# Graph network on one core: who builds the one-hots of the first two layers' sums, and how the gather's index columns are copied

### What does this kernel compute?

```python
def gat_conv(h, src, dst, fc_w, attn_l, attn_r, bias, heads, out_feats):
    feat = (h @ fc_w.T).reshape(n, heads, out_feats)
    el = jnp.sum(feat * attn_l, axis=-1)
    er = jnp.sum(feat * attn_r, axis=-1)
    e = jax.nn.leaky_relu(el[src] + er[dst], 0.2)
    m = jax.ops.segment_max(e, dst, num_segments=n)
    ex = jnp.exp(e - m[dst])
    ssum = jax.ops.segment_sum(ex, dst, num_segments=n)
    a = ex / ssum[dst]
    rst = jax.ops.segment_sum(feat[src] * a[..., None], dst, num_segments=n)
    return rst + bias.reshape(heads, out_feats)
...
h0 = gat_conv(inputs, src, dst, fc1_w, attn_l1, attn_r1, bias1, H1, D1)   # layer 1
h2 = gat_conv(h1, src, dst, fc2_w, attn_l2, attn_r2, bias2, H2, OUT)      # layer 2
# layer 3: scores = (Q[dst] * (K[src] + 0.2 * rel)).sum / 8, softmax by dst, agg = segment_sum(w * V[src])
```

### Which lines change?

POOL's one-hots, with their columns and semaphores, are gone; DVE makes all eight of a group in layers 1 and 2. POOL's gathers of these two layers copy each item's index column singly: the column of an odd item is copied one pair ahead, that of an even item right before its gather, with a wait for it. Layer 3 keeps the old loop, under a new name.

```diff
+                def index(u, s, g):
+                    nc.gpsimd.tensor_copy(
+                        index_slot[:, s, g:g + 1],
+                        src_i[:, bass.ds(u * (ring * GROUP) + (s * GROUP + g), 1)]).then_inc(pool_step, 1)
+
+                def landed(u, s):
+                    pool.wait_ge(gathered[s], u * (16 * GROUP) + (uses(n, s) * 16 * GROUP))
...
-                def gather(u, s, ends, kept=False, hot_of=None):
+                def gather(u, s, ends):
+                    ahead = u + (s + 1) // ring, (s + 1) % ring
+                    pool.wait_ge(slot_used[s], u + (uses(n, s) + 1))
+                    if not ends:
+                        landed(*ahead)
+                    for g in range(GROUP):
+                        if g % 2 == 0:
+                            index(u, s, g)
+                            pool.wait_ge(pool_step, u * (ring * GROUP) + (s * GROUP + g + 2 + step.n))
+                            pool.sem_inc(slot_claimed, 1)
+                        nc.gpsimd.indirect_dma_start(
+                            rows_of_slot(s)[:, g, :], None, table,
+                            bass.IndirectOffsetOnAxis(ap=index_slot[:, s, g:g + 1], axis=0),
+                        ).then_inc(gathered[s], 16)
+                        if g % 2 == 0:
+                            if g + 3 < GROUP:
+                                index(u, s, g + 3)
+                            elif not ends:
+                                index(*ahead, 1)
...
-                        if hot_of and g % (GROUP // HOT_ITEMS) == GROUP // HOT_ITEMS - 1:
-                            hot(hot_of[1], g // (GROUP // HOT_ITEMS))
...
-                    for o in ("pe", "dve"):
-                        pool.wait_ge(phase[o], STAGES.index(("sum1", "sum2")[n]))
...
+                    landed(0, 0)
+                    index(0, 0, 1)
+                    with nc.gpsimd.Fori(0, turns) as u:
+                        for s in range(ring):
+                            gather(u, s, False)
+                    for s in range(rest):
+                        gather(turns, s, s + 1 == rest)
...
-                            if g == GROUP - HOT_ITEMS and n < HOT_STAGES:
-                                pe.wait_ge(hot_made, u * (SLOTS * HOT_ITEMS) + ((s + 1 + n * GROUPS) * HOT_ITEMS))
...
-                    m = GROUP - HOT_ITEMS if n < HOT_STAGES else GROUP
                     vec.tensor_tensor(
-                        onehot[:, z, 0:m], ps[:, SHARE_BANK:SHARE_BANK + 1, IOTA_AT:IOTA_AT + P].broadcast_to([P, m, P]),
-                        block_dst[:, bass.ds(first, m)].unsqueeze(2).broadcast_to([P, m, P]),
+                        onehot[:, z], ps[:, SHARE_BANK:SHARE_BANK + 1, IOTA_AT:IOTA_AT + P].broadcast_to([P, GROUP, P]),
+                        block_dst[:, bass.ds(first, GROUP)].unsqueeze(2).broadcast_to([P, GROUP, P]),
                         ALU.is_equal)
```

More of the change, by code:

```diff
@@ L44 @@
 H1, H2, H3 = 8, 1, 4
-HOT_ITEMS = 2
 UB = 5
@@ L338, in graph_layers @@
         weighted_made = sem("weighted_rows_made")
-        hot_made, hot_known = sem("sum_onehots_made"), sem("sum_columns_known")
-        hot_slot = sb("hot_slot", [P, 2, HOT_ITEMS])
         logits_made, logits_t, ends_made, ends_t, stitched, carried, numer_made, shares_in, factor_in, factor_made = (
@@ L418, in graph_layers @@
         HALF = GROUPS // 2
-        HOT_AHEAD, HOT_STAGES = 2, 2
         HALVED = GROUP // 2
@@ L768, in multiplied @@
                     pool.wait_ge(pair_read, u * (2 * SLOTS) + (2 * s + 3))
[L770 to L805, removed]
@@ L808, in gather, with gather_halving @@
+                def gather_halving(u, s, ends, kept=False):
                     if s % 2 == 0:
@@ L817, in gather @@
                         pool.wait_ge(values_stored[s], u * 16)
-                    if kept:
                         multiplied(u - 1, s)
-                    if hot_of:
-                        hot_ready(*hot_of)
                     pool.sem_inc(slot_claimed, 1)
@@ L828, in gather @@
                         ).then_inc(gathered[s], 16)
-                        if hot_of and g % (GROUP // HOT_ITEMS) == GROUP // HOT_ITEMS - 1:
-                            hot(hot_of[1], g // (GROUP // HOT_ITEMS))
-                            if g == GROUP - 1:
-                                hot_columns(hot_of[0] + (hot_of[1] + 1) // ring, (hot_of[1] + 1) % ring)
                         if kept and g % 2:
                             halve(u - 1, s, g // 2)
[L836 to L848, removed]
@@ L850, in gathers @@
-                if n == 0:
-                    for s in range(ring):
[L852 to L859, removed]
-                    for o in ("pe", "dve"):
-                        pool.wait_ge(phase[o], STAGES.index(("sum1", "sum2")[n]))
-                    hot_columns(0, 0)
-                    for s in range(HOT_AHEAD):
-                        hot_group(0, s)
+                if n == 2:
+                    indices(0, 0)
+                    for s in range(ring):
+                        gather_halving(0, s, False)
@@ L865, in gathers @@
                     with nc.gpsimd.Fori(0, turns - 1) as u:
                         for s in range(ring):
-                            gather(u + 1, s, False, False, (u + (s + HOT_AHEAD) // ring, (s + HOT_AHEAD) % ring))
-                else:
-                    for s in range(ring):
-                        gather(0, s, False)
-                    with nc.gpsimd.Fori(0, turns - 1) as u:
+                            gather_halving(u + 1, s, False, True)
+                    for s in range(rest):
+                        gather_halving(turns, s, s + 1 == rest, True)
+                else:
+                    landed(0, 0)
+                    index(0, 0, 1)
+                    with nc.gpsimd.Fori(0, turns) as u:
@@ L884, in gathers @@
                             halve(TURNS - 1, s, g)
-                step.add(GROUPS // 2)
+                step.add(GROUPS // 2 if n == 2 else ITEMS)
             gathers(0, tab_feat1, "node1")
@@ L1152, in group_sums @@
                     for g in range(GROUP):
-                        if g == GROUP - HOT_ITEMS:
-                            pe.wait_ge(hot_made, c * (SLOTS * HOT_ITEMS) + (s + 1) * HOT_ITEMS)
                         if g % 4 == 0:
@@ L2085, in build @@
                         dve.wait_ge(sum_mm, c * CHUNK_COUNT + (0, CREDIT - 1, CREDIT + GROUP // QUAD, CREDIT + 2 * GROUP // QUAD)[g])
-                    m = GROUP - HOT_ITEMS
                     vec.tensor_tensor(
-                        onehot[:, z, 0:m], ps[:, SHARE_BANK:SHARE_BANK + 1, IOTA_AT:IOTA_AT + P].broadcast_to([P, m, P]),
-                        block_dst[:, bass.ds(c * CHUNK + g * GROUP, m)].unsqueeze(2).broadcast_to([P, m, P]),
+                        onehot[:, z], ps[:, SHARE_BANK:SHARE_BANK + 1, IOTA_AT:IOTA_AT + P].broadcast_to([P, GROUP, P]),
+                        block_dst[:, bass.ds(c * CHUNK + g * GROUP, GROUP)].unsqueeze(2).broadcast_to([P, GROUP, P]),
                         ALU.is_equal)
```

### What does the profiler show before the change?

One profiled execution on the slowest core, in us unless ns is written; L12 is line 12 of the kernel. 1 busy time (PEld: TensorE's weight loads), 2 busy tenths in 40 slices (PEclk: granted clock), 3 DMA queues, 4 the chain that ended last, 5 costly groups with the idle time before them and its releaser, 6 DMA issues.

```text
span 2848.0 us, 31424 instructions
## 1 busy us (share of the span) xinstructions
PE 1696.2 (60%) x7573; PEld 1196.8 (42%) x7574; DVE 1501.2 (53%) x2438; ACT 406.0 (14%) x809; POOL 1515.2 (53%) x1929
## 2 busy tenths in 40 slices
PE   3834554545457844445555557757767676659965
PEld 1433432333334543333333343334444454447743
DVE  3255554646455477322222236445555565679978
ACT  0100000000001200000000003423334343210112
POOL 0083677777760182577777760177778778500000
PEclk8855676767678855676766678866767677779965
DMA  0363233333321364232323322388988988667611
GB/s 24 107 142 92 76 89 86 88 89 87 88 66 41 92 170 105 73 88 85 87 85 87 86 70 65 122 275 282 284 292 276 288 278 281 220 228 270 246 34 58
DMA packets 217765, 399.04 MB, mean 140 GB/s; under 512 B 32450, under 2 KB 154491, under 8 KB 211067
## 3 DMA queue, kind: packets, MB, share of 16 engines
q0 software_dynamic: 73216, 219.89, 25.8%
q1 hardware_dynamic: 144507, 178.71, 20.4%
HBM read 327.27 MB, written 71.20 MB: 140 GB/s over the span
## 4 chain that ended last, share of the span: by engine, by line
POOL 32%; PE 23%; issue 19%; DVE 13%; DMA 6%; another core or an unknown queue 4%; SPq 1%; POOLq 1%; DVEq 1%; ACT 0%; ACTq 0%
POOL row_space L825 26%; PE ps L1071 5%; DMA arena<-rows_block_dst 5%; POOL arena L791 4%; PE ps L1021 4%; PE ps L1232 3%; DVE arena L1850 2%; PE ps L948 2%; PE ps L1209 2%; DVE arena L1653 1%; PE ps L1158 1%; DVE arena L1741 1%; POOL arena L763 1%; PE ps L1253 1%
## 5 line engine op out<-in xcount | busy, mean ns | idle before, releaser
L825 POOL DMA_INDIRECT row_space<-tab_feat,index_slot x768 | 774.0, 1008 | 301.3 <-issue 229.6
L1071 PE MATMUL ps<-arena 128*128 128x257 f32 (+1 forms) x1664 | 499.8, 466 | 281.9 <-POOL arena L791 242.2
L1071 PEld LDWEIGHTS ps<-arena 128*128 128x128 f32 x1664 | 380.2, 236 | 401.5 <-issue 328.6
L825 POOL DMA_INDIRECT row_space<-tab_kv,index_slot x416 | 397.8, 956 | 131.4 <-issue 100.5
L1158 PE MATMUL ps<-arena 128*128 128x265 f32 x832 | 269.1, 485 | 148.6 <-DVE arena L2098 41.4
L1842 DVE TENSOR_TENSOR arena<-ps,block_dst 128x768 f32<-128x768 f32 (+1 forms) x104 | 113.4, 1091 | 418.5 <-PE ps L1071 414.2
L1021 PE MATMUL ps<-acc,arena 128*128 x832 | 317.1, 547 | 0.0
L1158 PEld LDWEIGHTS ps<-arena 128*128 128x128 f32 x832 | 193.0, 241 | 210.0 <-issue 169.0
L1850 DVE TENSOR_TENSOR arena<-row_space,ps 128x2048 f32<-128x2048 f32 x104 | 236.8, 2277 | 0.0
L1021 PEld LDWEIGHTS ps<-acc,arena 128*128 128x128 f32 x832 | 216.4, 273 | 45.7
L1741 DVE TENSOR_TENSOR arena<-row_space,ps 128x1024 f32<-128x1024 f32 x104 | 126.8, 1219 | 177.0 <-remote 132.4
(11 more groups left out here) (321 smaller groups left out, 2370.8 us busy)
## 6 DMA issues: line engine op xcount, KB each, us to landing
item_v<-row_space SPq DMA_DIRECT2D x52, 1024.0 KB
row_space<-item_v SPq DMA_DIRECT2D x52, 1024.0 KB, 4.8
arena<-rows_block_dst SPq DMA_DIRECT2D x156, 128.0 KB
row_space<-tab_feat,index_slot POOLq DMA_INDIRECT x832
arena<-rows_src_low SPq DMA_DIRECT2D x52, 128.0 KB
arena<-rows_type SPq DMA_DIRECT2D x52, 128.0 KB
row_space<-tab_kv,index_slot POOLq DMA_INDIRECT x416
arena<-in_x_t SPq DMA_DIRECT2D x50, 128.0 KB, 2.2
```

Of the source, the lines that this page charges most:

```text
L825: nc.gpsimd.indirect_dma_start(rows_of_slot(s)[:, g, :], None, table, bass.IndirectOffsetOnAxis(ap=index_slot[:, s, g:g + 1], axis=0),).th ...
L1071: last = nc.tensor.matmul(ps[:, SUM_BANKS:2 * SUM_BANKS][:, bass.ds(bs[g], 1), 0:width].rearrange("p a d -> p (a d)"), onehot[:, s % 2, g, ...
```

### What were the times without the change?

| | before |
|---|---|
| median of the runs | 2844.84 us |
| the profiled execution's own time | 2849.79 us |
| its span | 2848.0 us |
| PE, PEld busy | 1696.2 us, 1196.8 us |
| DVE, ACT busy | 1501.2 us, 406.0 us |
| POOL busy | 1515.2 us, 1929 instructions |
| chain that ended last | POOL 32%, PE 23%, issue 19%, DVE 13%, DMA 6% |
| of it, POOL's gathers of line 825 | 26% |
| gathers of layers 1 and 2 after the first 64 (L825) | x768, 1008 ns each |
| POOL one-hots (L791) | x208, 636 ns each |

### Faster or slower?

The edit cost 2.5% of the run time.

The changed kernel takes 2920.31 us (median of 10 runs, 2916.98 to 2926.85), the kernel before 2862.57 us beside it (2839.42 to 2902.89). The ratio is 1.0247, 95% interval 1.0221 to 1.0274: slower, as forecast. The ratio is of runs in the faster of two states alone, in which the kernel before takes some 2850 us, so it is not the quotient of the two medians. The profiled executions are 2918.1 us and 2848.0 us long, 70.1 us apart.

What follows compares the result with a forecast made beforehand. The prediction took POOL's gathers to bound both sums: 128 us more for longer groups, less about 35 us coming back, gave +93 us, rounded down a little to 2930 us, range 2790 to 2975 us.

Steps and rivals of the forecast that it cites:

- POOL's gathers bound both sums; DVE and TensorE keep up: Both sum stages: POOL's gathers set the pace, 12.02 us a group of eight; DVE's two extra one-hots are off the path.
- A waited copy whose wait is followed by an increment costs 0.82 us: POOL's new loop: gap of 0.82 us before the gather, a pair 3.37 us, a group 13.5 us, about 1.45 us more.
- 64 us a layer, 128 us for both: Gathers inside the sums: the longer group over 44 groups of each layer adds 64 us, 128 us for both.
- Some 7 us a layer come back at the start: Start of each sum: the first gather no longer waits for TensorE to finish a group, some 7 us less a layer.
- 15 us come back at the end of sum2, little in sum1: End of the sums: TensorE no longer has six groups left after the gathers; sum2 perhaps 15 us less, sum1 little.
- The way to the other side: POOL's loop: increment free, gap 0.27 us, pair 2.8 us, group 11.3 us, about 2750 us; faster by over 2%: 0.15.

### Why was the prediction right?

**The main cause.** The change is slower because POOL, which sets the pace of both sums, spends 13.3 to 13.5 us on average on a group of eight gathers instead of 12.1 to 12.3 us, which made the gathers of each sum 55 us longer. The avoidable part is the 0.81 us between each waited index copy and its gather. With only the increment moved ahead of the wait (and the loop written out, which alone took 2921.17 us in one run) the gap fell from 0.81 to 0.27 us and the time from 2920.31 to 2814.46 us. And with two such waits in a group instead of four, behind copies that nobody reads, and the real index columns copied 16 at a time, a group took 11.6 to 11.8 us on average and the kernel 2775.03 us, 145 us less than the changed one; the gathers of the two sums together were 151 us shorter (517.7 and 510.5 us, against 593.3 and 586.0).

Step by step:

- *POOL's gathers bound both sums; DVE and TensorE keep up.* Right for this change: gathered rows end DVE's waits (408.2 us on the weighting in layer 2, 270.7 us on the logits of layer 1).
- *A waited copy whose wait is followed by an increment costs 0.82 us, not 0.27 us, so a pair takes 3.37 us and a group 13.5 us.* Right: 0.81 us, 3.30 us and 13.2 us, with a little more at group ends, 13.3 to 13.5 us on average. The small miss is the gather behind the waited copy, which took 0.97 us and not the 1.04 us of the kernel before. There the first gather behind a one-hot took 1.03 to 1.04 us even where no copy stood between them, so the 1.04 us went with the one-hot and not with the wait.
- *64 us a layer, 128 us for both.* Measured 55.2 and 55.4 us, together 110.6 us: 1.26 us a group where 1.45 was put. The new group came out as forecast on average; the old one was put at 12.02 us from one stretch of sum2, but took 12.1 to 12.3 us on average.
- *Some 7 us a layer come back at the start, since the first gather no longer waits for TensorE.* Right: the lag from the first weighting to POOL's first work fell from 9.6 to 2.5 us in sum1 and from 9.4 to 2.5 us in sum2.
- *15 us come back at the end of sum2, little in sum1.* Right: sum2's last eviction followed the last gather by 26.5 us before and by 10.9 us after; in sum1 the tail grew by 1.7 us.
- *Not in the sum:* 13 us less elsewhere: sum1's first weighting came 3.6 us earlier, the way from sum1 to sum2 was 3.9 us shorter, and the rest behind sum2 5.4 us. The runs do not tell why. All together 110.6 - 13.9 - 15.5 + 1.7 - 12.9 = 70.0 us, and the profiled executions differ by 70.1 us. The forecast's sum was 128 - 35 = 93 us: it put the gathers 17 us too high, what comes back 7 us too high (its named terms, 7 + 7 + 15, make 29 and not 35), and left out these 13 us.
- *The way to the other side: a gap of 0.27 us, a group of 11.3 us, 2750 us.* It did not happen. Its sum also slips: the terms of its pair give 2.75 us and so a group of 11.0 us, which would have been about 2720 us. When the gap was made 0.27 us, a pair took 2.77 us, but the kernel 2814 us. What fails there is that only POOL's pace counts: with all columns copied ahead four pairs took 10.7 us and the kernel 2847 to 2906 us, and with the 16-column copies and no one-hots on POOL the gathers came every 1.25 us and the kernel took 2956 us (1.0369 of the kernel before, interval 1.0241 to 1.0498). There DVE's one-hots started up to 29.6 us late, 326.7 us in all, waiting for TensorE's count of finished sums. A pause of 1 us ahead of every fourth gather, with no other edit, took that kernel from 2956 to 2775 us.

So the forecast rested partly on luck: it took for granted that a quicker POOL makes a quicker sum, and the changed kernel is slow enough on POOL for that not to matter. Without POOL's one-hots and without the gaps the kernel is slower still (2956 us; 39 us of its loss lie inside the sums and 78 us in the stages ahead of them). In the changed kernel no one-hot waited for a late count, but its four gaps in a group cost POOL more than the one-hots did (2920 us); two suffice (2775 us). Whether the gaps count as pauses, or by the slower pace that they give POOL, the runs do not separate.

The Trainium skill, Perfetto Trace Analysis, section Per-engine timelines, says that an instruction of the sequencer alone waits in the sequencer and the next is decoded only behind it, while a GpSimd instruction waits in a queue behind decoding. The traces agree as far as they go: 0.81 us where the increment carries the wait, 0.27 us where the gather does. The same section says that a matmul's end in the profile is an estimate, and that its semaphore is updated only once PSUM acknowledges the write. It names no length. That order fits rows by which TensorE is done at 1382.66 us while the one-hot that waits for its count starts at 1405.07 us, but not by itself 22 us between them; whether the matmuls or only their counts came late, and by what mechanism gathers hold them up, no run here shows.

### What carries over to other kernels?

Price a wait by what stands right behind it: the same stalled wait cost 0.27 us when the gather carried it and 0.81 us when an increment stood between them, and nothing when it was already met. Before taking work from an engine that issues gathers, try the bare kernel with an idle pause in that work's place: here 1 us of pause in four gathers was worth 181 us to the kernel that had none. A shorter group on the engine that sets the pace is not yet a shorter stage; look at whose signals come late when it runs faster.

### What was not expected of the hardware?

- Back-to-back gathers from POOL (one each 1.25 us) delay what TensorE tells the others: one-hots that wait for its count started up to 29.6 us late, and 11 of 15 such waits ended 5.1 to 5.3 us after POOL had filled its ring and stopped. With gaps of 0.8 us in every pair, or 1 us in four gathers, DVE waits for gathered rows again; with gaps of 0.15 to 0.30 us alone, or 1 us in eight gathers, 305 to 317 us of late starts remain, and most of these waits end while POOL gathers.
- A wait that is already met and an increment behind it add nothing between two gathers (0.30 us with and without).
